# Second attention: the near bias added as three bf16 parts by four narrow matmuls per bank

### What does this kernel compute?

```python
Q = (x @ Wq.T + bq).reshape(Bb, Tt, H, hd).transpose(0, 2, 1, 3)   # 16 heads of 16
K = (x @ Wk.T + bk).reshape(Bb, Tt, H, hd).transpose(0, 2, 1, 3)
V = (x @ Wv.T + bv).reshape(Bb, Tt, H, hd).transpose(0, 2, 1, 3)
scores = jnp.einsum('bhqd,bhkd->bhqk', Q, K) / jnp.sqrt(jnp.float32(hd))
pos = jnp.arange(Tt)[None, :] - jnp.arange(Tt)[:, None]
idx = jnp.clip(pos + TB_LEN // 2, 0, TB_LEN - 1)                   # TB_LEN = 125
tp = time_bias[:, :, idx]
tp = jnp.squeeze(tp, axis=1)[None, None]
scores = scores + jax.nn.sigmoid(et_gate) * tp + is_gate
attn = jax.nn.softmax(scores, axis=-1)
context = jnp.matmul(attn, V)
```

### What does the change do?

The near bias is kept as three bf16 parts instead of two float32r ones. They are stacked on 96 rows: for each block of 32 keys, row 32 s + i holds part s of key i of the block. The stationary operand is a 96 x 32 matrix of three stacked identities. One matmul gives 32 output partitions with all three parts summed; four of them, to four different groups of 32 output partitions, replace the two full-width ones. The score matmul ahead of them stays at full width. The constant by which near units are weighed in the interleaving goes from 300 to 700 columns. The preparation at the start of the kernel splits the band into three parts and moves them with 12 small DMAs.

```diff
-V_EXTRA, BAND_EXTRA = 480, 300
+CG = 32
+V_EXTRA, BAND_EXTRA = 480, 700
...
-    t.ident_r = sb("ident_r", [P, P], F32R)
+    t.eyes = sb("eye_by_part", [3 * CG, CG], BF16)
...
-    t.band = [sb(f"band{i}", [P, BAND], F32R) for i in range(2)]
+    t.near = sb("bias_near", [3 * CG, P // CG, BAND], BF16)
...
+                sp.wait_ge(near_ready, 1)
+                for s in range(3):
+                    for c in range(P // CG):
+                        sp.dma_start(t.near[CG * s:CG * (s + 1), c, :], near_part[CG * c:CG * (c + 1), s, :]
+                                     ).then_inc(near_in, 16)
...
-                dve.tensor_copy(t.ident_r[:], t.ident[:])
+                for s in range(3):
+                    mine = slice(CG * s, CG * (s + 1))
+                    dve.tensor_copy(t.eyes[mine, :], t.ident[mine, mine])
...
-                        chain(dve.tensor_copy(t.band[0][:], psB[:, 0:BAND]))
-                        chain(dve.tensor_tensor(t.band[1][:], psB[:, 0:BAND], t.band[0][:].bitcast(F32), ALU.subtract))
+                        chain(dve.tensor_copy(near_part[:, 0, :], psB[:, 0:BAND]))
+                        chain(dve.tensor_tensor(near_rest[:], psB[:, 0:BAND], near_part[:, 0, :], ALU.subtract))
+                        chain(dve.tensor_copy(near_part[:, 1, :], near_rest[:]))
+                        dve.tensor_tensor(near_part[:, 2, :], near_rest[:], near_part[:, 1, :], ALU.subtract
+                                          ).then_inc(near_ready, 1)
...
                     if c0 < c1:
-                        for i in range(2):
-                            mm = pe.matmul(bank[:, c0 - q0:c1 - q0], t.ident_r[:], t.band[i][:, c0 - o:c1 - o],
+                        for c in range(0, P, CG):
+                            mm = pe.matmul(bank[c:c + CG, c0 - q0:c1 - q0], t.eyes[:],
+                                           t.near[:, c // CG, c0 - o:c1 - o],
                                            start=False, stop=True, skip_group_check=True)
```

More of the change, by code:

```diff
@@ L16 @@
 F32 = mybir.dt.float32
-F32R = mybir.dt.float32r
 BF16 = mybir.dt.bfloat16
@@ L167, in start @@
         fp = [tb_(f"far_part{i}", [KT, S], BF16) for i in range(3)]
+        near_rest = tb_("near_rest", [P, BAND])
+        near_part = tb_("near_part", [P, 3, BAND], BF16)
         n = moment_buffers(tb_)
@@ L177, in start @@
                    "ids_ready", "made", "zeroed", "key_out", "turned", "moved", "placed", "sig", "chain", "row_ready",
-                   "row_out", "sheared", "strip_in", "col_in", "band_ready", "parts_ready", "parts_out",
+                   "row_out", "sheared", "strip_in", "col_in", "band_ready", "near_ready", "near_in", "parts_ready", "parts_out",
                    "lora_turned", "lora_moved", "delta_ready", "added", "stats_ready", "var_ready", "root_ready") as (
@@ L182, in start @@
             (ids_f_ready, ids_turned, ids_ready, made, zeroed, key_out, turned, moved, placed, sig, chain_sem,
-             row_ready, row_out, sheared, strip_in, col_in, band_ready, parts_ready, parts_out,
+             row_ready, row_out, sheared, strip_in, col_in, band_ready, near_ready, near_in, parts_ready, parts_out,
              lora_turned, lora_moved, delta_ready, added, stats_ready, var_ready, root_ready) = more[2 * B:]
@@ L236, in _ @@
                 sp.wait_ge(parts_out, 48)
+                sp.wait_ge(near_in, 16 * 3 * (P // CG))
                 sp.wait_ge(placed, 16 * 2 * HEADS)
```

### What did one profiled run look like?

The page is one execution under the profiler, slowest core; times in us unless marked ns, Lnnn a source line. Parts: engine busy times, 40 slices in busy tenths (PEclk is TensorE's granted clock), DMA queues, the critical chain, the costliest instruction groups (busy, mean ns, idle before and its releaser), DMA issues. The chain is left out here.

```text
span 2986.1 us, 48554 instructions
## 1 busy us (share of the span) xinstructions
PE 2433.7 (82%) x16539; PEld 1531.8 (51%) x16539; DVE 1616.2 (54%) x3762; ACT 1286.6 (43%) x2743; POOL 643.2 (22%) x1060
## 2 busy tenths in 40 slices
PE   4673888988876199999983869999999999993475
PEld 2341233333335199999972525555555555552453
DVE  4686777776725111111106658677776776732833
ACT  0241655555542033333321625565665655661032
POOL 7451333333323511111110000000000000001443
PEclk6785999999985599999996969999999999996587
DMA  4256544433202423333313762232223223105365
GB/s 116 71 163 130 77 70 66 71 66 66 45 13 58 153 72 103 110 96 102 129 39 131 244 112 34 41 61 42 41 44 62 37 41 53 32 13 127 83 176 192
DMA packets 216508, 252.12 MB, mean 84 GB/s; under 512 B 38844, under 2 KB 166796, under 8 KB 216133
## 3 DMA queue, kind: packets, MB, share of 16 engines
q1 hardware_dynamic: 172614, 168.61, 26.1%
q0 software_dynamic: 19776, 44.22, 4.8%
q10 hardware_dynamic: 23872, 36.19, 3.8%
HBM read 276.06 MB, written 87.74 MB: 122 GB/s over the span
## 5 line engine op out<-in xcount | busy, mean ns | idle before, releaser
L1071 ACT ACTIVATE attn_prob<-attn_ps_scores_and_out 128x512 f32<-128x512 f32 (+3 forms) x1792 | 886.6, 554 | 678.0 <-PE attn_ps_scores_and_out L986 371.0
L771 DVE CUSTOM_DVE_ANT_0 attn_junk<-attn_ps_aux,all_bias_strip 128x1024 bf16<-128x1024 f32 x512 | 612.3, 1223 | 210.4 <-PE attn_ps_aux L754 207.5
L754 PE MATMUL attn_ps_aux<-attn_k_rows,attn_q_rows 96*128 96x512 bf16 (+3 forms) x1792 | 508.6, 372 | 108.4 <-DMA attn_k_rows<-qk_parts 71.1
L986 PE MATMUL attn_ps_scores_and_out<-attn_q_rows,attn_k_rows 122*128 122x512 bf16 (+4 forms) x1792 | 573.9, 363 | 17.9 <-ACT attn_prob L1071 12.8
L771 DVE CUSTOM_DVE_ANT_0 attn_junk<-attn_ps_aux,attn_mask 128x896 bf16<-128x896 f32 (+7 forms) x512 | 362.8, 753 | 111.3 <-PE attn_ps_aux L754 109.4
L993 PE MATMUL attn_ps_scores_and_out<-all_band,all_ident_r 128*128 128x192 f32 (+2 forms) x1280 | 338.8, 360 | 0.0
L754 PEld LDWEIGHTS attn_ps_aux<-attn_k_rows,attn_q_rows 96*128 96x128 bf16 x1792 | 131.4, 99 | 395.2 <-DVE attn_mx L771 202.7
L1606 ACT ACTIVATE experts_hidden<-experts_ps_hidden,kept_b 128x128 f32<-128x128 f32 x568 | 162.7, 368 | 346.9 <-PE experts_ps_hidden L1559 346.9
L993 PEld LDWEIGHTS attn_ps_scores_and_out<-all_band,all_ident_r 128*128 128x128 f32 x1280 | 243.7, 193 | 68.5 <-issue 0.8
L986 PEld LDWEIGHTS attn_ps_scores_and_out<-attn_q_rows,attn_k_rows 122*128 122x128 bf16 (+1 forms) x1792 | 166.5, 98 | 214.9 <-ACT attn_prob L1071 89.5
L1022 PE MATMUL attn_ps_scores_and_out<-attn_prob,attn_v 128*32 128x256 f32 x4096 | 274.1, 385 | 0.7 <-ACT attn_prob L1071 0.7
(11 more groups left out here) (234 smaller groups left out, 2424.8 us busy)
## 6 DMA issues: line engine op xcount, KB each, us to landing
experts_w<-L_ffn_W ACTq DMA_DIRECT2D x142, 1024.0 KB
qk_parts<-proj_part SPq DMA_DIRECT2D x192, 128.0 KB, 2.3
attn_q_rows<-qk_parts SPq DMA_DIRECT2D x192, 128.0 KB, 4.3
attn_k_rows<-qk_parts SPq DMA_DIRECT2D x192, 128.0 KB, 6.8
v_rows<-proj_v_stage SPq DMA_DIRECT2D x16, 1024.0 KB, 4.8
attn_v<-v_rows SPq DMA_DIRECT2D x32, 512.0 KB, 8.3
combine_y_rows<-y_rows SPq DMA_DIRECT2D x24, 512.0 KB, 7.7
experts_x_tile<-x_rows SPq DMA_DIRECT2D x71, 128.5 KB, 2.1
```

The lines of the kernel that those rows point to most:

```text
L754: mm = pe.matmul(cols[:, h, k0:k1], qst[g % G][0:PROD, j + h, qt * P:(qt + 1) * P], kst[g % G][0:PROD, j + h, k0:k1], start=True, stop=True)
L771: ins = dve.tensor_tensor_reduce(junk[:, n % 4, h * w:(h + 1) * w], cols[:, h, 0:w], added, 1.0, NEG, ALU.add, ALU.max, mx[:, g % 2, c + h ...
L986: mm = pe.matmul(bank, kst[g % G][0:KS, j, kt * P:(kt + 1) * P], qst[g % G][0:KS, j, q0:q1], start=True, stop=True)
L1071: act.activation(prob[:, n % PROB_SLOTS, at:512], psS[:, n % S_SLOTS, at:512], ACT.Exp).then_inc(probs_ready, 1)
```

### How long did it take before?

| | before |
|---|---|
| median of 3 runs | 2993.7 us (2987.43 to 2994.9) |
| profiled execution | 2987.82 us, span 2986.1 us |
| granted TensorE clock, mean of the span | 0.887 |
| TensorE matmul busy, whole span | 2433.7 us (82%) |
| VectorE busy | 1616.2 us (54%) |
| ScalarE busy | 1286.6 us (43%) |
| TensorE, 2200 to 2400 us (second attention) | 199.82 us of 200 |
| VectorE, ScalarE there | 143.33 us, 122.53 us |
| near-bias matmuls (line 993), whole span | 338.8 us busy, 1280 of them, 360 ns mean |

### Faster or slower?

Run time went up by 1.4%.

| | before | after |
|---|---|---|
| median | 2994.3 us (4 runs, 2987.4 to 3001.6) | 3038.5 us (4 runs, 3032.5 to 3042.2) |
| ratio | | 1.0145, 95% interval 1.0116 to 1.0175 |
| profiled execution | 2987.8 us, span 2986.1 | 3037.7 us, span 3036.0 |
| granted TensorE clock over the span | 0.887 | 0.882 |
| first attention (first to next stage's first matmul) | 634.2 us | 652.7 us |

The kernel is 44 us slower. Only 24 us of it arose in the second attention, where the change was made. Another 19 us arose in the first attention, whose instructions are the same in both kernels. The rest of the span differs by 7.8 us in this pair of executions, 4.6 of it behind the first matmul of the last experts; the medians lie 44 us apart and not 50, and this part wasn't followed.

The account below looks back on a forecast made before the run. The prediction took TensorE to bound the second attention: 0.34 to 0.39 us per near bias against 0.23, 640 times, is 70 to 100 us; with smaller terms about 85 us more, giving 3080 us, range 3020 to 3150.

Parts of the forecast that it names:

- TensorE sets the pace in the second attention: Second attention: TensorE is busy 199.82 of 200 us, so a near unit's TensorE cost reaches the end one for one, 640 times.
- The removed float32r matmuls are cheap: Near units, second attention: the two float32r matmuls of 256 columns cost about 0.23 us, despite their listed busy time.
- Going over from full-width to narrow matmuls costs 0.09 us: Between score matmul and narrow matmuls: 0.09 us, from products with V starting after 0.32 us instead of 0.23.
- Four narrow matmuls take 0.25 us: Near units: four bf16 matmuls at the 0.063 us each of the products with V take 0.25 us.
- The way back to full width: After a near unit's narrow matmuls: returning to full-width matmuls is hidden at best, some 0.05 us on top at worst.
- A product with V right behind a near unit saves a change of width: Second attention: where a product with V directly follows a near unit, one width change is saved, perhaps 15 us in all.
- Loads of the small weights that are not hidden: Near units: unhidden loads of the four small weights may add perhaps 15 us in all.
- The preparation adds a few microseconds at most: Start of the kernel: splitting and moving the band adds a few microseconds at most.
- The other side: Near units: no width-change wait, four bf16 matmuls cost 0.13 us for 0.23; kernel takes 2930 us; faster had chance 0.13.

### Why was the prediction right in direction and wrong in its sum?

The forecast was 3080 us, from 3020 to 3150, and slower; measured were 3038.5 us, 44 us more than before. Two things make up the 44 us, and the forecast had only the first. The main causes: the narrow matmuls with the new weight cost 24 to 29 us (second attention 1023.7 us against 1000.1; with all tiles put back at their addresses the changed kernel took 3015.9 us against 2986.5), and the rest, 15 to 23 us, comes from tiles that no longer start at multiples of 256 bytes (64 unused bytes alone made the kernel before slower by 19.1 us; with 448 unused bytes the changed kernel's loss against the kernel before went from 44.2 to 29.4 us). That the time fell inside the range is therefore luck: without the second cause, the changed kernel took 3015.9 us (448 unused bytes) and 3014.0 us (192), both below the range.

- **TensorE sets the pace in the second attention.** Right for all but its end: it was busy 199.84 of 200 us after the change too, and fell back by some 1.9 us in each group of 64 score units. In the last two of the 16 groups it fell back no further; in the very last, with no maxima left, it waits for ScalarE's exponentials.
- **The removed float32r matmuls are cheap, 0.23 us per unit of 256 columns and not their listed busy time.** Right: with them left out the kernel took 110.5 us less (a lower bound, as TensorE then also waited at times), while their busy time was 338.8 us. The forecast took 0.23 us for all 640 units; those of 192 and 64 columns cost 0.20 and 0.14.
- **Going over from full-width to narrow matmuls costs 0.09 us, read from the start of the products with V.** Right: the narrow matmuls start 0.31 us after the score matmul instead of 0.22. The bf16 matmuls, which need no exponential, start as late as the products do (0.31 and 0.32 us), so the argument that the products wait there for none held. The Trainium skill says in "TensorEngine Tiling (Array Packing)", Key Properties, that changing the tiling mode drains the engine. The trace agrees in that each change costs time; that it is a drain, and not the weight load that begins only with its matmul there, no run here shows.
- **Four narrow matmuls take 0.25 us, at the pace of the products with V, 0.063 us each.** This is the step that failed. That pace, of products 256 float32 columns wide, did not carry over. In front of a product with V the four bf16 matmuls added 0.08 us for 256 columns, 0.05 for 192 and under 0.01 for 64, and the product started 0.12, 0.09 and 0.04 us after the first of them; with three of the four left out a near unit of 256 columns took 0.53 us instead of 0.54. Whether the type is the reason was not tested. The Trainium skill, "TensorE: Matmul & The Clock Gate", Measured speedup vs the span model, gives about 4 ns per further tile; 0.01 us for three tiles agrees with it.
- **The way back to full width costs nothing at best and 0.05 us at worst.** Too small: a unit that returns to full width pays 0.24 us more for its four matmuls than one that goes on narrow, 0.09 of it on the way in and some 0.15 on the way back. This error and the one before it went against each other. The near bias costs 0.32 us, not 0.34 to 0.39, and is 0.08 to 0.09 us dearer than before, not 0.11 to 0.16: 52 us over 640 units, not 86.
- **A product with V right behind a near unit saves a change of width, 15 us in all.** Too small: 102 such pairs save both changes, 0.24 us each, about 24 us. The new weight of 700 had reduced them from 133; put back to 300 it made the second attention 6 us shorter (1017.4 us).
- **Loads of the small weights that are not hidden may add another 15 us.** They add no such term of their own: three of the four loads and matmuls gone brought 6 us in all.
- **The preparation adds a few microseconds at most.** Added alone to the kernel before it gave a ratio of 1.0000. That the same lines also move every later tile by 448 bytes was not thought of.
- **The other side: four concurrent bf16 matmuls cost little more than one, and there is no change of width.** Its first half was true (0.54 us for four, 0.53 for one), its second was not: the changes cost 0.24 us a pair. Only both together give the measured 24 us.

The forecast's 85 us for the second attention were 61 too many: 34 for the price of a unit, 9 for the pairs, 15 for the loads, and the few that are left mostly at the attention's ends. The 19 us of the first attention were not in it; so the time came out 41 us lower than forecast.

What the chain from alignment to time is made of is shown in part. With tiles 64 bytes past a multiple of 256, the 512-byte pieces of the loads of V took a median of 34 ns instead of 27, in five kernels against five; the fold of the sums landed after 3.4 us instead of 3.0, VectorE waited for it for 24.5 us instead of 17.8, TensorE for VectorE's maxima for 103.6 and 31.2 us (weight loads and matmuls) instead of 93.0 and 25.6, and the granted clock between 300 and 850 us was 0.95 instead of 0.97 of full speed: 66 us of these 550 at 1.2 GHz, instead of 39. (The figures from the fold on compare the two kernels of the change.) Which of the tiles (V, queries and keys, the one that the fold reads) matters was not separated. One execution with misaligned tiles (one narrow matmul of four) had a first attention of only 639.7 us, close to the 637.9 us of an aligned one. VectorE waited 23.2 us for the fold there too, but only 37 us passed at 1.2 GHz, where the other four misaligned ones had 51 to 66 us and the five aligned ones 37 to 48. So part of the loss seems to go through the clock that was granted, and it varies between executions; no run holds the clock fixed to show it.

### What carries over to other kernels?

Before a full-width matmul is cut into narrow ones, count the changes of width: here going to narrow and back cost 0.24 us of TensorE, three times what the four matmuls added inside a narrow block. Narrow work pays when it is put next to other narrow work; one or four narrow matmuls, to different groups of output partitions, made hardly a difference (0.01 us). When a change alters the size of a long-lived tile, look at where all the tiles behind it now start before explaining the time: compare a stage that the change doesn't touch, and pad. A forecast can land in its range by two errors and an effect that it didn't have; only the runs with one piece changed show that.

### What did the runs show of the hardware that was not expected?

- A tile that starts 64 bytes past a multiple of 256 made 512-byte pieces written into it 7 ns slower (34 against 27 ns at the median), and the kernel 0.66% slower with nothing else changed. Starts 128 past were not tried. The Trainium skill, "DMA: Bandwidth & Descriptors", How a descriptor splits into AXI transactions, says that the first transaction of a descriptor that starts off a 256-byte boundary begins at the boundary below, and that the unused bytes are fetched all the same. The trace agrees in direction; the page's rule is about what is read, and here the side that moved is the one written, so no run here shows that this is the mechanism.
- Float32r matmuls of 256 columns with a 128 x 128 weight load each cost about 0.12 us in a stream (0.23 to 0.24 for two), though they are listed with 375 ns at the mean and their weight loads with 193 ns.
- A change from full-width to narrow output tiles cost 0.09 us, the same ahead of float32 and of bf16 narrow matmuls (0.32 and 0.31 us behind the start of the score matmul), and the way there and back together 0.24 us, the same with 256, 192 and 64 columns and with one matmul or four. At each change the weight load began with its matmul, not under the one before.
